# Selective scan in rows and columns: u turned in pairs of chunks in the row pass, column sums added in the order of y, and products with constants at three waits

### What does this kernel compute?

```python
def _cross_scan(x):
    x0 = x.reshape(B, H * W, C)
    x1 = jnp.transpose(x, (0, 2, 1, 3)).reshape(B, H * W, C)
    return jnp.stack([x0, x1, x0[:, ::-1], x1[:, ::-1]], axis=2)
...
dt = jax.nn.softplus(dts + dtb)      # 6 heads of 32 channels in each direction
decay = jnp.exp(dt * As)
xu = dt[..., None] * us
...
def step(h, inp):
    dec, xu_t, b_t, c_t = inp
    h = dec[:, :, None, None] * h + xu_t[..., None] * b_t[:, :, None, :]
    y = jnp.einsum('bkdn,bkn->bkd', h, c_t)
    return (h, y)
...
return ys + us * Dsr
```

### What was edited?

- In the row pass PE turns two chunks of u at once: two transposes per pair, straight from u, where there were four, from the doubled copy. ACT then writes each chunk from PSUM twice, to the upper and the lower half of the partitions of a new ring `ut` of 16 chunks in the arena, and DVE scales from there and not from PSUM. Two pairs are turned and four chunks kept ahead of the sums, before the loop starts. The column pass keeps the old way, with its first copies and transposes in the same place.
- In columns `y` is no longer walked with the columns outermost: the additions go over it in its own order, and PSUM is the operand that is read with a stride. This holds for the additions in the loop and for those of the carried part.
- PE gets two 512-column products with constants, whose results nobody reads, at each of three waits: before the first products of layer 0, at the end of their first stage, and between the last `ch_ready` and the last `carry_added` of an image.

```diff
@@ -76,6 +76,8 @@
...
+UPAIRS = 8
+AHEAD = 2
...
@@ -198,7 +200,11 @@
...
-        bct = take(2 * 4 * CB * Q).rearrange("p (k g t) -> p k g t", k=2, g=4)
+        bct_flat = take(2 * 4 * CB * Q)
+        bct = bct_flat.rearrange("p (k g t) -> p k g t", k=2, g=4)
...
+        ut = bct_flat[:, 0:2 * UPAIRS * DI].rearrange("p (s n) -> p s n", s=2 * UPAIRS)
         st = take(2 * NST)
...
@@ -276,10 +282,14 @@
         def y_chunks(o, q):
             cs = slice(YB * q, YB * (q + 1))
-            return y4[:, :, cs, :] if o == 0 else y4[:, :, :, cs].rearrange("p g h w -> p g w h")
+            return y4[:, :, cs, :] if o == 0 else y4[:, :, :, cs]
...
+        def y_sums(o, q):
+            return y_bank(q) if o == 0 else y_bank(q).rearrange("p g c t -> p g t c")
...
@@ -646,6 +657,7 @@
...
+                warm(2, 4)
                 pe.wait_ge(tr_act, img * 4 + 4)
...
@@ -665,6 +677,7 @@
...
                     job[0] += 1
+                warm(2, 0)
...
@@ -826,6 +839,16 @@
...
+                    def turn_pair(p):
+                        if p >= 2:
+                            pe.wait_ge(uc_ready, img * NC + 2 * (p - 1))
+                        apart(pe)
+                        for g in range(HALF):
+                            i = nc.tensor.transpose(bank[p % 2][:, g * C:(g + 1) * C],
+                                                    u4[:, g, 2 * p:2 * p + 2, :].rearrange("p a b -> p (a b)"), ident(C))
+                        i.then_inc(ut_ready, 1)
                     if o == 0:
                         bc(o, 0)
...
@@ -840,7 +863,10 @@
...
+                        for p in range(AHEAD):
+                            turn_pair(p)
                         sums()
+                        pe.wait_ge(uc_ready, img * NC + 2)
                     else:
...
@@ -860,22 +886,27 @@
...
-                    def turn_u(c):
-                        pe.wait_ge(uc_ready, n0 + (c + 1))
-                        reuse(pe, up_ready, n0, c, 2)
+                    def turn_column(c):
+                        pe.wait_ge(ud_ready, img * NC + (c + 1))
+                        if c >= 2:
+                            pe.wait_ge(up_ready, n0 + (c - 1))
                         apart(pe)
                         for g in range(HALF):
                             i = nc.tensor.transpose(bank[c % 2][:, g * C:(g + 1) * C],
                                                     ud[0:C, c % 4, g].rearrange("p k t -> p (k t)"), ident(C))
-                        i.then_inc(ut_ready, 1)
-                    for c in range(2):
-                        turn_u(c)
+                        i.then_inc(udt_ready, 1)
+                    if o == 1:
+                        for c in range(2):
+                            turn_column(c)
                     def turn_u_later(c):
-                        if c >= 2:
-                            turn_u(c)
+                        p, k = divmod(c, 2)
+                        if o == 0 and k == 0 and p + AHEAD < NP:
+                            turn_pair(p + AHEAD)
+                        if o == 1 and c >= 2:
+                            turn_column(c)
...
@@ -992,8 +1023,9 @@
...
+                pe.wait_ge(ch_ready, (img + 1) * 2 * NP)
+                warm(2, 0)
                 pe.wait_ge(carry_added, (img + 1) * 2 * NQ)
-                pe.wait_ge(ch_ready, (img + 1) * 2 * NP)
...
@@ -1123,10 +1155,22 @@
...
+                    def keep_twice(c):
+                        p, k = divmod(c, 2)
+                        if k == 0:
+                            act.wait_ge(ut_ready, img * NP + p + 1)
+                            if p >= UPAIRS:
+                                act.wait_ge(up_ready, n0 + 2 * (p - UPAIRS) + 2)
+                        for d in range(2):
+                            i = ac(ut[Q * d:Q * d + Q, c % (2 * UPAIRS), :], bank[p % 2][Q * k:Q * k + Q, 0:DI], ACT.Copy)
+                        i.then_inc(uc_ready, 1)
                     def copy_u_twice(c):
-                        reuse(act, ut_ready, n0, c, 4)
+                        if c >= 4:
+                            act.wait_ge(udt_ready, img * NC + (c - 3))
                         ac(ud[0:C, c % 4], chunk(u4, o, c).unsqueeze(2).broadcast_to((C, HALF, 2, Q)),
-                           ACT.Copy).then_inc(uc_ready, 1)
+                           ACT.Copy).then_inc(ud_ready, 1)
...
@@ -1182,14 +1226,20 @@
...
+                    if o == 0:
+                        for c in range(2 * AHEAD):
+                            keep_twice(c)
                     decays_of_sums()
-                    for c in range(2):
-                        copy_u_twice(c)
+                    if o == 1:
+                        for c in range(2):
+                            copy_u_twice(c)
                     ph.end()
                     def copy_u_later(c):
-                        if c >= 2:
-                            copy_u_twice(c)
+                        if o == 0 and c + 2 * AHEAD < NC:
+                            keep_twice(c + 2 * AHEAD)
+                        if o == 1 and c + 2 < NC:
+                            copy_u_twice(c + 2)
...
@@ -1218,9 +1268,9 @@
                         q, k = divmod(c, YB)
                         if o == 0 and k == YB - 1:
                             act.wait_ge(inner_ready, n0 + (c + 1))
-                            ac(y_chunks(o, q), y_bank(q), ACT.Copy).then_inc(inner_kept, 1)
-                    skewed([(2, copy_u_later), (0, decay), (-3, state_in), (-5, keep_inner)])
+                            ac(y_chunks(o, q), y_sums(o, q), ACT.Copy).then_inc(inner_kept, 1)
+                    skewed([(0, decay), (0, copy_u_later), (-3, state_in), (-5, keep_inner)])
                     ph.end()
...
@@ -1612,10 +1662,14 @@
                     def scale_u(c):
-                        dve.wait_ge(ut_ready, n0 + (c + 1))
+                        if o == 0:
+                            dve.wait_ge(uc_ready, img * NC + c + 1)
+                        else:
+                            dve.wait_ge(udt_ready, img * NC + c + 1)
                         reuse(dve, inner_ready, n0, c, 4)
+                        src = ut[:, c % (2 * UPAIRS), :] if o == 0 else bank[c % 2][:, 0:DI]
                         v.tensor_tensor(up[:, c % 4].rearrange("p (r d) -> p r d", r=R),
-                                        bank[c % 2][:, 0:R * DH].rearrange("p (r d) -> p r d", r=R),
+                                        src.rearrange("p (r d) -> p r d", r=R),
                                         rc(dt)[:, one(c), :].rearrange("p c r -> p (c r)").unsqueeze(2).broadcast_to((128, R, DH)),
                                         ALU.mult).then_inc(up_ready, 1)
...
@@ -1631,7 +1685,7 @@
                         q, k = divmod(c, YB)
                         if o == 1 and k == YB - 1:
                             dve.wait_ge(inner_ready, n0 + (c + 1))
-                            v.tensor_tensor(y_chunks(o, q), y_chunks(o, q), y_bank(q), ALU.add).then_inc(inner_kept, 1)
+                            v.tensor_tensor(y_chunks(o, q), y_chunks(o, q), y_sums(o, q), ALU.add).then_inc(inner_kept, 1)
                     v.memset(state(0)[:, :, 0:1], 0.0)
...
@@ -1654,7 +1708,7 @@
                         q, h = divmod(p, YB // 2)
                         if h == YB // 2 - 1:
                             dve.wait_ge(carry_ready, n0 // 2 + (p + 1))
-                            v.tensor_tensor(y_chunks(o, q), y_chunks(o, q), y_bank(q), ALU.add).then_inc(carry_added, 1)
+                            v.tensor_tensor(y_chunks(o, q), y_chunks(o, q), y_sums(o, q), ALU.add).then_inc(carry_added, 1)
```

More of the change, by code:

```diff
@@ L317, in build @@
         decf_laid, decb_laid = sem("decf_laid"), sem("decb_laid")
-        uc_ready = sem("uc_ready")
+        uc_ready, ud_ready = sem("uc_ready"), sem("ud_ready")
+        udt_ready = sem("udt_ready")
         tok_ready, tok_out, tok_dve = sem("tok_ready"), sem("tok_out"), sem("tok_dve")
```

### What did one profiled run look like?

How to read it: one execution, slowest core, us unless ns; L and a number is a source line. 1 busy time by engine, 2 the same in 40 slices (tenths; PEclk the granted TensorE clock), 3 DMA queues, 4 the chain that set the end, 5 groups by cost and what they waited for, 6 DMA issues and landing times.

```text
span 1337.8 us, 44004 instructions; the slowest of 8 cores (1315.4 to 1337.8 us)
## 1 busy us (share of the span) xinstructions
PE 1224.8 (92%) x19096; PEld 878.6 (66%) x19096; DVE 805.6 (60%) x1392; ACT 645.4 (48%) x1494; POOL 426.3 (32%) x661
## 2 busy tenths in 40 slices
PE   4999999989989988889999999999899999898897
PEld 4887853456558755558997878534555586555587
DVE  4422249958864479965353122499587654799554
ACT  2544314446654457745125443145466544576451
POOL 5000000017666237765000000000166660576640
PEclk9999999989999989999659999999899999899999
DMA  6000000000000010040010000000100000100001
GB/s 112 2 1 1 1 0 1 0 19 11 4 3 2 3 25 4 4 73 2 13 37 1 1 1 2 1 0 0 26 4 4 3 3 2 26 4 4 2 3 48
DMA packets 33310, 15.25 MB, mean 11 GB/s; under 512 B 32288, under 2 KB 32864, under 8 KB 32992
## 3 DMA queue, kind: packets, MB, share of 16 engines
q1 hardware_dynamic: 31776, 12.14, 4.6%
q10 hardware_dynamic: 1344, 0.30, 0.1%
HBM read 6.10 MB, written 3.15 MB: 7 GB/s over the span
## 4 chain that ended last, share of the span: by engine, by line
PE 80%; DVE 11%; issue 4%; ACT 2%; DMA 1%; ACTq 1%; DVEq 0%; PEldq 0%
PE bank L982 9%; PE bank L710 7%; PE bank L698 7%; PE bank L925 7%; PE bank L890 6%; PE bank L869 5%; PE bank L911 5%; PE bank L965 5%; PE bank L758 4%; DVE arena L1486 4%; PE bank L787 4%; PE bank L1004 4%; PE bank L720 2%; PE bank L546 2%; PE bank L814 2%
## 5 line engine op out<-in xcount | busy, mean ns | idle before, releaser
L1309 POOL TENSOR_TENSOR arena<-arena 128x96 f32<-128x96 f32 x256 | 127.4, 516 | 362.7 <-ACTq L351 362.7
L390 POOL TENSOR_TENSOR arena<-arena 128x384 f32<-128x384 f32 x128 | 145.2, 1134 | 111.2 <-ACT arena L1212 96.4
L1608 DVE TENSOR_TENSOR r<-a,tri 128x768 f16<-128x768 f16 x256 | 166.0, 649 | 1.1 <-PE bank L890 0.9
L1309 POOL TENSOR_TENSOR arena<-ecum,arena 128x96 f32<-128x96 f32 x256 | 135.3, 560 | 85.5 <-PE bank L965 70.9
L890 PE MATMUL bank<-r,after 128*128 128x384 f16 x512 | 127.2, 329 | 14.2 <-DVE arena L390 10.5
L1128 ACT ACTIVATE arena<-arena 96x256 f32<-96x256 f32 x256 | 136.7, 536 | 0.5
L1080 ACT ACTIVATE arena<-bank,bias 128x384 f32<-128x384 f32 x144 | 83.7, 581 | 102.9 <-PE bank L698 99.4
L1465 DVE COPY arena<-bank 96x384 f32<-96x384 f32 x48 | 39.3, 818 | 152.7 <-PE bank L710 152.5
L1486 DVE SCALAR_TENSOR_TENSOR arena<-arena,wconv 96x1024 f32<-96x1024 f32 x88 | 112.2, 1280 | 23.0 <-ACT arena L1106 20.5
L982 PE MATMUL bank<-arena 32*32 32x128 f32 x3072 | 125.3, 271 | 0.0
L1657 DVE TENSOR_TENSOR arena<-arena,bank 96x512 f32<-96x512 f32 x64 | 63.9, 998 | 98.8 <-PE bank L982 98.6
(11 more groups left out here) (167 smaller groups left out, 2035.4 us busy)
## 6 DMA issues: line engine op xcount, KB each, us to landing
arena<-dec SPq DMA_DIRECT2D x4, 780.0 KB, 7.2
arena<-in_x SPq DMA_DIRECT2D x2, 1536.0 KB, 12.2
out<-arena SPq DMA_DIRECT2D x8, 384.0 KB, 2.9
arena<-in_x SPq DMA_DIRECT2D x2, 768.0 KB, 16.5
cst<-in_consts SPq DMA_DIRECT2D x1, 483.0 KB, 4.4
wbc<-in_wbc SPq DMA_DIRECT2D x1, 192.0 KB, 3.3
arena<-in_W2T ACTq DMA_DIRECT2D x1, 144.0 KB, 4.8
arena<-in_W ACTq DMA_DIRECT2D x1, 144.0 KB, 13.6
```

What stands on the lines that cost most here:

```text
L390: return eng.tensor_tensor(mk[:, c % WRING].rearrange("p (r t) -> p r t", r=R), decays, gm3[:, c, :].unsqueeze(1).broadcast_to((128, R, Q) ...
L1309: return tt(own_rows(c), rc(weight)[:, c, :].rearrange("p (g r) -> p g r", g=HALF).unsqueeze(3).broadcast_to((128, HALF, RH, N)), tok3[:, ...
L1608: v.tensor_tensor(r16[:, c % 2].rearrange("p k (t r) -> p k t r", r=R), a16[:, :, R * c:R * c + R].unsqueeze(2).broadcast_to((128, 2, Q, R ...
```

### What were the times without the change?

| | before |
|---|---|
| time, median of 3 | 1327.1 us (1325.99 to 1327.22) |
| the profiled execution: its own time / span of its slowest core | 1339.81 us / 1337.8 us |
| spans of the other seven cores | 1315.4 to 1324.5 us |
| granted clock, mean of the slowest core / of the others | 0.955 / 0.963 to 0.972 |
| busy share of PE, DVE, ACT, POOL | 92%, 60%, 48%, 32% |
| chain that ended last: PE, DVE, issue, ACT | 80%, 11%, 4%, 2% |

### What was predicted before the run?

The prediction took TensorE to bound the row loop and VectorE the column loop. Gains of 13 + 7 + 2 = 22 us, less 1 for what ScalarE delays, gave 1306 us, with a range of 1296 to 1317.

### Did it help?

The kernel now needs 2.2% more time.

The changed kernel takes 1356.9 us (median of 5, 1355.54 to 1358.39) where the kernel before takes 1327.1: 1.0218 times as long, with a 95% interval of 1.0188 to 1.0248. It is about 30 us slower; 1306 was forecast.

What follows compares the result with a forecast made beforehand.

Steps and rivals of the forecast that it cites:

- bound by its fullest engine: Both loops: TensorE, 84.5 of 94 us busy, sets rows; VectorE, 90.7 of 101.2 us, sets columns; the change relieves each.
- The way to a slower kernel that it named: Row loop: ScalarE's copies cost nearer 493 ns, ScalarE's 98.5 us set it, columns gain nothing: 1336 us; slower overall 0.04.
- The turn in pairs: Row loop: 32 dropped turns at 0.22 us give TensorE 7 us; taken as 6.5 us per loop, 13 us for two images.
- The copies' price: Row loop: each ScalarE read of 192 columns from PSUM takes about 340 ns, so 128 copies take 43 us.
- ScalarE's sum: Row loop: 64 old copies of 27 us become 43 us, so ScalarE's 62.5 us become about 79, short of 87.
- The column sums: Column loop: sixteen additions of 1308 ns should halve, some 9 us of VectorE's time; 3.5 us per loop, 7 us for two images.
- The last addition ahead of the projection: Before the projection: this addition shortens by about 0.5 us per image; with the loop starting sooner, 2 us together.
- The earlier start of the loop: Loop start: a little sooner without the late copies; 2 us together with the shorter last addition before the projection.
- The constant products: TensorE's extra products lie in waits: they cost nothing and, on most cores, gain nothing.

### Why was the prediction wrong?

**The main cause.** The change moved ScalarE's copies of u from in front of the exponential to behind it and ahead of state_in, in the row pass and in the column pass. With the copies alone put back in front, the kernel took 1321.4 us in place of 1356.9, that is 0.9973 times the kernel before in place of 1.0218. The same move made alone in the kernel before cost 1.4% (1.0143). With the copies behind the exponential but after state_in the kernel took 1318.3 us, so the place that costs is the one ahead of state_in.

**Why it costs.** The chunks are tied by a loop through two engines. TensorE's products add_state, which make what two chunks add to the state, wait until ScalarE has read those of the last pair out of PSUM (its step state_in); behind add_state TensorE makes the logarithms of later decays; ScalarE takes their exponential and only then comes to state_in, since its queue goes in order. What stands between the exponential and state_in lengthens every period: with two copies of 0.33 us in it, it takes 3.33 us per pair, 32 pairs a loop, where the kernel before needed 3.0 in all (96.0 us for 32). The row loop went from 96.0 to 109.8 us with no engine over 80% busy, the column loop from 100.4 to 103.4 although VectorE had 11 us less to do in it.

**The step that failed.** The prediction took each loop as bound by its fullest engine, TensorE in rows and VectorE in columns, and summed busy times. Of ScalarE it asked whether the work fits (79 us in an 87 us loop), not in what order it stands. The line of the diff that reorders the queue was left out of the sum. The way to a slower kernel that it named, copies out of PSUM of near 493 ns, did not happen.

**The turn in pairs, forecast at 6.5 us per row loop: nothing.** The saving on TensorE is real: over a whole row loop (mean of four cores and both images) it is busy 79.4 us in the changed kernel and 84.9 in the kernel before, 5.5 us where 7 were forecast. But with the order mended the row loop is 99 us, 3 us above the kernel before. Two other engines took up the gain. First VectorE: the prediction said only that it no longer waits for the turn, and gave the scaling the same duration. With both operands in SBUF it took 523 to 620 ns for 355, and VectorE was 88 to 90 us busy of 90. Scaling from PSUM again, all else equal (both chunks of a pair from the same rows, so with a wrong u), brought the row loops from 99.3 to 96.7 us in the mean of all cores. The Trainium skill, "SBUF — State Buffer", section "SBUF: two separate sides", says that VectorE, in an operation with two SBUF inputs, and a GpSimd operation that reads SBUF take turns on a port pair: whichever "starts first gets the pair for the whole instruction; the other fully blocks". The traces agree: from PSUM the scaling takes 343 to 358 ns in 59 cases, from the arena, all else equal, 344 to 934 in 60; in the kernel with the copies in front one that starts inside GpSimd's product takes 1.15 us, and one that starts before it 0.35. Second ScalarE: with the scaling back in PSUM it is 46.0 of 50 us busy, and VectorE waits 14.8 us for it. That this keeps the row loop at the old 96 us wasn't tried alone, so it is read from the trace and not shown.

**The copies' price, forecast at 340 ns: right; ScalarE's sum: 6 us short.** They took 325 ns, 128 of them a row pass. But ScalarE was busy 85.0 us in the changed row loop for 63.5 before, and not 79. The term taken off was too large: the records of the old copies overlap their neighbours', so 62 of them, 26 us by their durations, made up 16.6 us of the busy time; the 120 new ones in the loop make up 38.9.

**The column sums, forecast at 3.5 us per loop: right.** An addition took 673 ns for 1308, and alone in the kernel before they brought the column loop from 100.4 to 96.9 us and the kernel to 0.9943. In the changed kernel this gain, 7 us in all, was hidden under the order's cost.

**The last addition ahead of the projection, forecast at 0.5 us per image: right.** With the column sums alone TensorE waited 0.80 us for it where it had waited 1.38. The earlier start of the loop, the rest of that term, has no run of its own.

**The constant products, forecast at nothing.** They have no run of their own. Outside the four loops (rows and columns of two images), the mean of the eight cores is 926.5 us with all parts in and the order mended, and the same 926.5 us with the column sums alone and no such products. So no gain is visible; a few us either way stay open.

### What carries over to other kernels?

Where engines walk their queues in order, look for the loop that ties one iteration to the next and count what stands on it in each queue: copies that were early by four iterations cost 2.4% in front of an instruction on that loop, and nothing that shows at the two other places tried. A diff that reorders a tuple of steps is a change of schedule and needs its own term in the sum. An operand moved from PSUM to SBUF to relieve a bank can cost VectorE more than the bank did, where GpSimd works on SBUF beside it; and a load taken off the fullest engine is worth only the distance to the next one.

### What did the runs show of the hardware?

- Reading PSUM with a stride of 256 bytes in an addition of 96x512 costs VectorE nothing to speak of: 673 ns, where the same addition of the row pass's carried part, with all operands in their own order, took 684. The same stride on the SBUF operand and result had taken 1308 ns.
- Two operations on SBUF, VectorE's and GpSimd's, don't share the time evenly: single VectorE instructions of 0.35 and 0.54 us grew to 1.15 and 1.34 us beside GpSimd products of 1.1 us, while with one operand in PSUM the same scaling took at most 358 ns in 59 cases.
- In the profile before, the slowest core fell to a granted clock of 0.50 (1.2 GHz) at the projection of its first image, which TensorE reached after 1.38 us without work, and took 39.6 us for it (644.4 to 683.9 us), where the same stage of its second image took 21.6; the other seven cores stood at 1.00 from 630 to 655 us. In the five profiles with constant products in this wait none of the 80 projections fell. But without the products only this one of 48 did, in three profiles with waits of 1.38 or 0.80 us, so nothing here shows that the products prevent it.
